# Gated graph layer: the term "bias times degree" moves from the matrix engine to GpSimd and the vector engine

## The chip, the cores and the metric

The program runs on one core of one Trainium2 chip. The metric is the device time of one execution in microseconds (us), and the number that counts is the median over several executions. Names of engines as the profile writes them: PE is the matrix engine (PEld its weight loads), DVE the vector engine, ACT the scalar engine, POOL GpSimd, SP the engine that issues most of the DMAs.

## The reference, cut to what matters

Four graph layers run one after the other over the same 2048 nodes with 256 features each: attention (L0), mean aggregation (L1), a gated layer with five steps (L2), and hard attention (L3). The change is in the gated layer, whose step is

```python
for _ in range(5):
    s_in = state @ in_W.T + in_b
    s_out = state @ out_W.T + out_b
    a_in = Af @ s_in
    a_out = Af.T @ s_out
    a = concatenate([a_in, a_out, state])
    r = sigmoid(a @ r_W.T + r_b)
    z = sigmoid(a @ z_W.T + z_b)
    joined = concatenate([a_in, a_out, r * state])
    h_hat = tanh(joined @ h_W.T + h_b)
    state = (1 - z) * state + z * h_hat
```

`Af` is the 2048 x 2048 matrix of zeros and ones. Since the adjacency is linear, `Af @ (state @ in_W.T + in_b)` is `(Af @ state) @ in_W.T` plus the row sums of `Af` (the degree) times `in_b`, and likewise for the columns with `out_b`. The kernel multiplies the weights of `in`, `out` and the gates together once, so that a step needs only the two neighbour sums of the state and one product with the joined weights. What is left of `in_b` and `out_b` is, for each of the 768 gate rows, a vector entry times the in-degree of the node plus another entry times its out-degree. That is the term that the change moves.

## The kernel before

The state is kept transposed, features on the 128 partitions (2 blocks of 128) and nodes along the free dimension, as two f16 parts, high and low. The nodes are cut into NC = 4 chunks of CH = 512. The gate rows are cut into GT = 6 tiles of 128: tiles 0 and 1 are r, 2 and 3 are z, 4 and 5 are h.

PE's order in one of the 5 steps is written by hand. For chunk j = 0, 1, 2 it first makes the neighbour sums of chunk j + 1 (`neighbour_sums`, line 988: 4 banks of PSUM, 32 matmuls each) and then the gates of chunk j (`gates`). Chunk 3 has no sums ahead of it, so the gates of chunk 2 and of chunk 3 follow each other directly. Then come the sums of chunk 0 for the next step. The first four steps are a hardware loop, the fifth is written out.

In `gates`, tile g accumulates in PSUM bank 4 + g % 3. First comes one matmul of the moved term (line 1382): 34 rows of `uv` (the two products of bias and gate weights, at rows 0, 1 and 32, 33) against 34 rows of `deg_rows` (the degrees), 512 columns. Then come 18 matmuls of 128 rows (line 1394) for tiles 0 to 3; tiles 4 and 5 have 12 first and 6 more at the end, after the r gate has been applied to the state (`rs`). Ahead of each tile PE waits for `gate_read`: the tanh of the tile three places before it has read the bank. Between tiles stand turns (line 1421): 8 transposes that bring a finished part of the new state back to nodes on partitions for the next step's sums. In chunk 2 they stand behind tiles 1, 2 and 3, in chunk 3 behind tiles 0, 2 and 3; each waits for `st_low` (the new state of its chunk) and for `sp_kept` (ACT has copied the turn before it out of its one bank). In the fifth step there are no turns; the gates of chunk 3 have blocks of 6 matmuls of the output layer (line 1459) between them.

ACT, in order: tanh of tiles 0 and 1 (line 1604), the high part of rs twice (line 1613), tanh of tiles 2 to 5, the high part of the new state twice (line 1624). The copy of a turn (line 1629) stands right behind the tanh of the tile that the turn follows.

DVE, in order, for chunk j: low parts of the sums of chunk j + 1 (line 1508), then `update`: s32 twice (line 1516), p twice (1522, waits for tanh 0 and 1), the low part of rs twice (1526), d, e, n for each of two blocks (1533, 1536, 1539; d waits for tanh 4 and 5), the low part of the new state twice (1543). All of `update` reads two tensors in SBUF. POOL has nothing to do in this layer.

The degrees are made once in the attention layer (`DegreeRows`), `uv` once in the load phase (`GatedWeights`), where it goes through the same scaling and splitting into two f16 parts as the weights; these parts are spilled to DRAM and reloaded behind the mean layer.

Of the kernel before, what the change touches and what calls it, by code (L numbers as in the profile page):

```python
# [18 lines left out]
P = 128  # L19
N = 2048  # L20
D = 256
NT = N // P
FT = D // P
# [28 lines left out]
class Chip:  # L52


    def __init__(self, nc, ctx, dram, out):
# [5 lines left out]
        self.pattern = ctx.enter_context(nc.sbuf_tensor("pattern", [P, 35], F16))  # L61
# [57 lines left out]
AT_FREE = 112 * KB + 28 * KB  # L119
AT_DEG = AT_FREE + 252 * KB // 4 + KB // 4  # L120
PARTS_BYTES = 27136
# [378 lines left out]
def attention_layer(c, S):  # L500
# [95 lines left out]
    with nc.Block() as block:  # L596
# [106 lines left out]
        def _(dve):  # L703
# [6 lines left out]
            nc.vector.memset(c.pattern[:, 1:34:32], 1.0).then_inc(pattern_made, 1)  # L710
# [240 lines left out]
class DegreeRows:  # L951
# [10 lines left out]
    def tensor(self, pe):  # L962
        for n, j in enumerate(self.chunks):
# [3 lines left out]
            for m, adj in enumerate(self.adjacency):  # L967
                for t in range(NT):
                    mm = self.nc.tensor.matmul(self.c.psum[0:34, bank, :], self.c.pattern[:, 1 - m:35 - m],
                                               adj[:, t, j * CH:(j + 1) * CH], start=(m == 0 and t == 0),  # L970
                                               stop=(m == 1 and t == NT - 1))
            mm.then_inc(self.made, 1)

    def keep(self, act, n):
        act.wait_ge(self.made, n + 1)
        j = self.chunks[n]
        self.nc.scalar.activation(self.rows[0:34, j * CH:(j + 1) * CH], self.c.psum[0:34, self.bank + n % self.banks, :],
# [17 lines left out]
def mean_layer(c, S):  # L995
# [25 lines left out]
    reloaded = sem("reloaded")  # L1021
# [3 lines left out]
    def sync(sp):  # L1025
# [160 lines left out]
    after.low, after.x_made, after.bias_kept, after.reloaded = low, x_made, bias_kept, reloaded  # L1186
    return after, sync, tensor, vector, gpsimd, scalar


class GatedWeights:  # L1190
# [6 lines left out]
    def __init__(self, c, S):  # L1197
        self.c, self.nc = c, c.nc
        self.NM = NM = (self.KT + 1) * self.G3
# [7 lines left out]
        self.io_b = c.view(AT_W + 26 * KB, [2 * FT, 34], F32)  # L1207
        self.io_col = c.view(AT_W + 26 * KB + 544, [2 * FT], F32)
# [3 lines left out]
        (self.loaded, self.io_zero, self.io_made, self.m_made, self.m_kept, self.uv_made, self.uv_kept, self.uv_zero,  # L1212
         self.uv_set) = (sem(n) for n in ("loaded", "io_zero", "io_made", "m_made", "m_kept", "uv_made", "uv_kept",
                                          "uv_zero", "uv_set"))

    def place(self, at):
        c = self.c
        self.m_hi, self.m_lo = c.view(at, [self.NM], F16), c.view(at + 10752, [self.NM], F16)
        self.o_hi, self.o_lo = c.view(at + 21504, [2 * FT * D], F16), c.view(at + 23552, [2 * FT * D], F16)
        self.uv = c.view(at + 25600, [self.G3], F16)  # L1220
# [14 lines left out]
    def tensor(self, pe):  # L1235
# [16 lines left out]
        pe.wait_ge(self.io_made, 8)  # L1252
        pe.wait_ge(self.m_kept, 12)
        for g in range(3):
            for k in range(2 * FT):
                mm = nc.tensor.matmul(c.psum[0:34, 4 + g, 0:D], self.io_b[:, k, :], self.wg[:, k, g * D:(g + 1) * D],
                                      start=(k == 0), stop=(k == 2 * FT - 1))
        mm.then_inc(self.uv_made, 1)

    def vector(self, dve):  # L1260
        nc, c, n = self.nc, self.c, 0
        nc.vector.memset(self.io_b, 0.0).then_inc(self.io_zero, 1)
        nc.vector.memset(self.uv, 0.0).then_inc(self.uv_zero, 1)
        nc.vector.memset(self.m32t[:, self.KT, :], 0.0).then_inc(self.uv_zero, 1)
        dve.wait_ge(self.io_zero, 1)
        dve.wait_ge(self.loaded, 96)
        for m in range(2):
            for k in range(FT):
                for at in (0, 32):
                    nc.vector.tensor_copy(self.io_b[:, FT * m + k, at + m:at + m + 1],  # L1270
                                          self.io_col[:, FT * m + k:FT * m + k + 1]).then_inc(self.io_made, 1)

        nc.vector.tensor_scalar(self.m32t[:, 2 * FT:self.KT, :], self.wg[:, 2 * FT:self.KT, :], 1.0 / STATE_SCALE, None,
                                ALU.mult).then_inc(self.uv_zero, 1)
# [10 lines left out]
        dve.wait_ge(self.uv_zero, 3)  # L1285
# [823 lines left out]
```

## Time and profile before

| | us |
|---|---|
| median of 3 runs | 2038.36 |
| lowest, highest | 2035.95, 2038.92 |
| the profiled execution | 2038.75 |
| its span in the trace | 2036.8 |

| engine | busy us (share of the span) |
|---|---|
| PE matmul | 1775.7 (87%) |
| DVE | 1016.5 (50%) |
| ACT | 844.2 (41%) |
| POOL | 89.0 (4%) |

The span is what the trace covers; the 1.95 us between it and the time of the same execution lie around it. The four layers follow each other: load and attention up to about 386 us, the mean layer to about 537 us, the gated layer to about 1633 us, hard attention to the end. The profile lists for each group of instructions how often it ran, how long one took and what its engine waited for ahead of it; the timeline lists instructions in order of time. The start of a matmul is measured, its end is modelled (each is shown with some 0.38 us), so that the pace of PE is read from start to start.

### The profile page before, as it was taken

How to read it: one execution, taken by the hardware profiler on the slowest of the kernel's cores; microseconds unless marked ns; L12 is line 12 of the kernel's file. 1: busy time of each engine (PE TensorE's matmuls, PEld its weight loads, DVE VectorE, ACT ScalarE, POOL GpSimd, SP SyncE). 2: the span in 40 equal slices, each digit the busy share in tenths (PEclk: the TensorE clock that was granted, in tenths of full speed). 3: DMA queues.
4: the chain of work that ended last, by engine and by line, in shares of the span. 5: the costliest groups of instructions: out<-in, count | busy, mean ns of one | idle time of the engine just before them, and what ended most of it. 6: DMA issues, size and time to landing. Idle time of an engine off the chain costs nothing. (4 is left out here: it accounts for less than half of the span.)

```text
span 2036.8 us, 32936 instructions
## 1 busy us (share of the span) xinstructions
PE 1775.7 (87%) x13440; PEld 947.7 (47%) x13440; DVE 1016.5 (50%) x1783; ACT 844.2 (41%) x818; POOL 89.0 (4%) x33
## 2 busy tenths in 40 slices
PE   5378999699999999999999999999999857666666
PEld 4248999355444444444444444444444423333333
DVE  5779987946122212112122302221222578999998
ACT  5639985411111221112111311131111346888887
POOL 2000000000000000000000000000000000323231
PEclk9579999899999999999999999999999968999999
DMA  8421110001000000000000000000000016655555
GB/s 314 162 86 44 44 45 3 24 1 72 1 1 0 1 1 1 1 1 1 1 1 1 1 1 1 1 1 1 1 0 1 1 44 131 114 113 108 112 112 108
DMA packets 152428, 84.25 MB, mean 41 GB/s; under 512 B 138856, under 2 KB 146664, under 8 KB 148968
## 3 DMA queue, kind: packets, MB, share of 16 engines
q1 hardware_dynamic: 152304, 82.42, 15.8%
q8 instruction: 100, 1.64, 0.3%
q14 instruction: 24, 0.20, 0.0%
HBM read 36.91 MB, written 5.64 MB: 21 GB/s over the span
## 5 line engine op out<-in xcount | busy, mean ns | idle before, releaser
L988 PE MATMUL psum<-arena 128*128 128x512 fp8e4 x2816 | 615.2, 380 | 8.1 <-DVE arena L1508 7.5
L1394 PE MATMUL psum<-arena 128*128 128x512 f16 x2160 | 487.0, 380 | 0.0
L988 PEld LDWEIGHTS psum<-arena 128*128 128x128 f16 x2816 | 275.1, 98 | 339.5 <-issue 12.1
L1394 PEld LDWEIGHTS psum<-arena 128*128 128x128 f16 x2160 | 201.6, 98 | 253.7 <-issue 27.2
L1948 DVE CUSTOM_DVE_ANT_0 arena<-psum,arena 128x1024 f32<-128x1024 f32 x256 | 302.0, 1249 | 2.5 <-issue 1.2
L1508 DVE SCALAR_TENSOR_TENSOR arena<-psum,arena 128x512 f16<-128x512 f32 x80 | 55.3, 692 | 436.2 <-ACT arena L1595 436.2
L2034 ACT ACTIVATE arena<-arena 128x2048 fp8e4<-128x2048 f32 x128 | 249.1, 1993 | 45.5 <-DVE arena L1948 45.5
L1848 PE MATMUL psum<-arena 128*128 128x512 f16 x512 | 162.1, 402 | 99.9 <-DVE arena L1948 93.6
L1604 ACT ACTIVATE arena<-psum,arena,scales 128x512 f32<-128x512 f32 x120 | 93.3, 777 | 368.6 <-PE psum L1394 368.6
L689 PE MATMUL psum<-arena 128*128 128x132 f16 x2048 | 191.3, 222 | 12.9 <-DVE arena L802 7.3
L1595 ACT ACTIVATE arena<-psum 128x512 f16<-128x512 f32 x80 | 47.8, 597 | 365.0 <-PE psum L988 365.0
L689 PEld LDWEIGHTS psum<-arena 128*128 128x128 fp8e4 x2048 | 187.0, 99 | 16.3 <-issue 16.3
L694 PE MATMUL psum<-arena 128*128 128x66 f16 x2048 | 190.6, 196 | 0.7 <-issue 0.7
L694 PEld LDWEIGHTS psum<-arena 128*128 128x128 fp8e4 x2048 | 185.8, 97 | 0.9 <-issue 0.9
L928 ACT ACTIVATE arena<-arena 128x2048 fp8e4<-128x2048 f32 x88 | 167.7, 1988 | 5.8 <-PE psum L689 5.8
L1533 DVE SCALAR_TENSOR_TENSOR arena<-arena 128x512 f32<-128x512 f32 x40 | 27.5, 688 | 273.1 <-ACT arena L1604 273.1
L1848 PEld LDWEIGHTS psum<-arena 128*128 (+1 forms) x512 | 30.3, 99 | 182.2 <-DVE arena L1948 95.3
L1862 PEld LDWEIGHTS psum<-arena 128*128 128x128 fp8e4 x2048 | 80.5, 100 | 37.4 <-issue 11.0
L1862 PE MATMUL psum<-arena 128*128 128x64 f16 x2048 | 84.1, 196 | 5.7 <-DMA arena<-arena 5.7
L1988 POOL TENSOR_SCALAR arena<-arena 128x2048 f32<-128x2048 f32 x14 | 76.1, 5435 | 281.6 <-ACT arena L2025 281.6
L1522 DVE SCALAR_TENSOR_TENSOR arena<-arena 128x512 f32<-128x512 f32 x40 | 27.7, 691 | 109.7 <-ACT arena L1604 109.7
L802 DVE TENSOR_TENSOR arena<-arena 128x1024 uint32<-128x1024 uint32 x64 | 75.9, 1218 | 4.2 <-ACT arena L928 4.0
(202 smaller groups left out, 1352.9 us busy)
## 6 DMA issues: line engine op xcount, KB each, us to landing
arena<-in_adj_dram SPq DMA_DIRECT2D x16, 1024.0 KB, 5.7
arena<-s_rows_dram SPq DMA_DIRECT2D x8, 1024.0 KB, 4.9
arena<-arena SPq DMA_DIRECT2D x48, 128.0 KB, 2.3
parts_dram<-arena SPq DMA_DIRECT2D x1, 3392.0 KB, 11.5
arena<-parts_dram SPq DMA_DIRECT2D x1, 3392.0 KB, 10.9
arena<-in_L_WgT_dram SPq DMA_DIRECT2D x1, 2304.0 KB, 14.9
arena<-in_x_dram SPq DMA_DIRECT2D x1, 2048.0 KB, 10.4
arena<-arena SPq DMA_TRANSPOSE x128, 3.0
```

The source lines that it names most:

```text
L689: mm = nc.tensor.matmul(o, buffer[:, t * P:(t + 1) * P], fg[:, u, j, 0:2, :, :].rearrange("p a b v -> p (a b v)"), start=(j == 0 and t % 3 ...
L694: last = nc.tensor.matmul(o[:, 2 * V:4 * V], a_cols[:, j, t * P:(t + 1) * P], fg[:, u, j, 2, :, :].rearrange("p b v -> p (b v)"), start=Fa ...
L802: nc.vector.tensor_tensor(pairs32[p], pairs32[p], a_cols32[:, p, :], ALU.bitwise_and).then_inc(edge_made, 1)
L928: nc.scalar.activation(pairs[p][:, j % 2, :], s_rep[:, n % 2, :], ACT.Sigmoid, scale=STEEP, bias=small["steep_d"][:, j, n:n + 1], saturate ...
L988: mm = nc.tensor.matmul(c.psum[:, bank, :], values[:, j, k * P:(k + 1) * P], moving[b // FT][:, j, chunk * CH:(chunk + 1) * CH], start=(j ...
L1394: mm = nc.tensor.matmul(bank, mp[b][:, k, g * P:(g + 1) * P], mov, start=False, stop=(last and n == total))
L1604: nc.scalar.activation(out[:, g % FT, :], c.psum[:, GB + g % 3, :], ACT.Tanh, bias=bias[:, g:g + 1], scale=scale).then_inc(gate_read, 1)
L1848: mm = nc.tensor.matmul(c.psum[:, 2 * (m % 3) + q, :], qs[:, k % H, bass.ds((2 * i + k // H) * P, P)], ks[:, k % H, col:col + CH], start=T ...
L1862: mm = nc.tensor.matmul(c.psum[:, 6 + u, 2 * HD * h:2 * HD * (h + 1)], marks_t[:, k % 4, t // 2, :, t % 2], values[:, t, h, :, :].rearrang ...
L1948: nc.vector.tensor_tensor_reduce(scores[:, k % 4, at], c.psum[:, 2 * (m % 3):2 * (m % 3) + 2, :].rearrange("p b n -> p (b n)"), mask[:, (k ...
L1988: nc.gpsimd.tensor_scalar(mask[:, t % 2, :], mask[:, t % 2, :], bias, None, ALU.min).then_inc(mask_ready, 1)
L2034: nc.scalar.activation(marks[:, n % 4, :], scores[:, n % 4, :], ACT.Exp, bias=best[:, n % 4, 1:2], scale=-1.0, saturate=False).then_inc(ma ...
```

## The change

PE no longer makes the term. In the load phase `uv` becomes a column: for each of the 12 (bias, tile) pairs one value per partition, made by 24 matmuls of one column and kept in a small tensor of its own. The weights that are scaled, split, spilled and reloaded lose their seventh block of 768 columns. In the mean layer SP stores the two degree rows to DRAM and, behind the reload of the weights, loads each of them spread over all 128 partitions. In the gated layer POOL makes for each gate tile in its order a share of 128 x 512 in three instructions (in-degree times a column, out-degree times a column, their sum), in two buffers in turn: share n waits until share n - 2 has been added. DVE adds the share to the PSUM bank of the tile, and the tanh waits for this add where it waited for PE. `p32` moves into the buffer of `th`.

```diff
@@ load phase: the term's weights
-        for g in range(3):
-            for k in range(2 * FT):
-                mm = nc.tensor.matmul(c.psum[0:34, 4 + g, 0:D], self.io_b[:, k, :], self.wg[:, k, g * D:(g + 1) * D],
+        for m in range(2):
+            for g in range(self.G3 // P):
+                at = self.G3 // P * m + g
+                for o in range(FT):
+                    mm = nc.tensor.matmul(c.psum[:, 4, at:at + 1], self.wg[:, FT * m + o, g * P:(g + 1) * P],
+                                          self.io_col[:, FT * m + o:FT * m + o + 1], start=(o == 0), stop=(o == FT - 1))
-        self.NM = NM = (self.KT + 1) * self.G3
+        self.NM = NM = self.KT * self.G3
@@ mean layer, SP
+        sp.dma_start(deg_dram, deg_rows[0:2, :]).then_inc(deg_stored, 16)
         sp.wait_ge(summed, FT * NC)
         sp.dma_start(S.weights.all, S.parts_dram).then_inc(reloaded, 16)
+        sp.wait_ge(deg_stored, 16)
+        for m, rows in enumerate((deg_rows, deg_out)):
+            sp.dma_start(rows, deg_dram[m, :].partition_broadcast(P)).then_inc(deg_spread, 16)
+        sp.wait_ge(deg_spread, 32)
@@ gated layer, PE
-                if 0 in kinds:
-                    nc.tensor.matmul(bank, uv[0:34, g * P:(g + 1) * P], deg_rows[0:34, j * CH:(j + 1) * CH],
-                                     start=first, stop=False)
@@ gated layer, DVE
+        def degree_share(s, j, g):
+            n = GT * (NC * s + j) + g
+            dve.wait_ge(share_made, n + 1)
+            dve.wait_ge(gate_done, n + 1)
+            bank = c.psum[:, GB + g % 3, :]
+            nc.vector.tensor_tensor(bank, bank, shares[:, g % 2, :], ALU.add).then_inc(shared, 1)
...
+            for g in range(FT):
+                degree_share(s, j, g)
+            for g in range(FT, 2 * FT):
+                degree_share(s, j, g)
             if between:
                 between()
+            for g in range(2 * FT, 3 * FT):
+                degree_share(s, j, g)
@@ gated layer, POOL
+    def gpsimd(pool):
+        pool.wait_ge(after.deg_spread, 32)
+        for n in range(STEPS * NC * GT):
+            j, g = n // GT % NC, n % GT
+            chunk, share = slice(j * CH, (j + 1) * CH), shares[:, n % 2, :]
+            if n >= 2:
+                pool.wait_ge(shared, n - 1)
+            nc.gpsimd.tensor_scalar(share, deg_in[:, chunk], uv[:, g:g + 1], None, ALU.mult).then_inc(parts_made, 1)
+            if n:
+                pool.wait_ge(share_made, n)
+            nc.gpsimd.tensor_scalar(out_share, deg_out[:, chunk], uv[:, GT + g:GT + g + 1], None, ALU.mult
+                                    ).then_inc(parts_made, 1)
+            pool.wait_ge(parts_made, 2 * n + 2)
+            nc.gpsimd.tensor_tensor(share, share, out_share, ALU.add).then_inc(share_made, 1)
@@ gated layer, ACT
-                act.wait_ge(gate_done, GT * (NC * s + j) + g + 1)
+                act.wait_ge(shared, GT * (NC * s + j) + g + 1)
```

PE, the first tiles of a chunk's gates, before: the one matmul of line 1382 stands ahead of each block of line 1394 (the register instructions of line 1367 are the wait for `gate_read`).

```order
2160 L1367 REGISTER_ALU
2161 L1382 MATMUL psum<-arena 128x512
2162 L1394 MATMUL psum<-arena 128x512 x18
2163 L1367 REGISTER_ALU
2164 L1382 MATMUL psum<-arena 128x512
2165 L1394 MATMUL psum<-arena 128x512 x18
```

The same place now, where line 1392 is the old line 1394.

```order
2159 L1368 REGISTER_ALU
2160 L1392 MATMUL psum<-arena 128x512 x18
2161 L1368 REGISTER_ALU
2162 L1392 MATMUL psum<-arena 128x512 x18
2163 L1368 REGISTER_ALU
2164 L1392 MATMUL psum<-arena 128x512 x18
```

Between two blocks of 18 (12 for tiles 4 and 5) only the wait is left.

DVE, `update` of one chunk from p on, before.

```order
500 L1522 SCALAR_TENSOR_TENSOR arena<-arena 128x512
501 L1520 REGISTER_ALU
502 L1521 REGISTER_ALU
503 L1522 SCALAR_TENSOR_TENSOR arena<-arena 128x512
504 L1526 SCALAR_TENSOR_TENSOR arena<-arena 128x512 x2
505 L1532 REGISTER_ALU
506 L1533 SCALAR_TENSOR_TENSOR arena<-arena 128x512
507 L1536 SCALAR_TENSOR_TENSOR arena<-arena 128x512
508 L1539 SCALAR_TENSOR_TENSOR arena<-arena 128x512
```

The same place now, where the lines 1529, 1533, 1544, 1547 and 1550 are the old 1522, 1526, 1533, 1536 and 1539, and line 1515 is the new add.

```order
521 L1515 TENSOR_TENSOR psum<-psum,arena 128x512
522 L1527 REGISTER_ALU
523 L1529 SCALAR_TENSOR_TENSOR arena<-arena 128x512
524 L1527 REGISTER_ALU
525 L1528 REGISTER_ALU
526 L1529 SCALAR_TENSOR_TENSOR arena<-arena 128x512
527 L1533 SCALAR_TENSOR_TENSOR arena<-arena 128x512 x2
528 L1512 REGISTER_ALU
529 L1515 TENSOR_TENSOR psum<-psum,arena 128x512 x3
530 L1512 REGISTER_ALU
531 L1515 TENSOR_TENSOR psum<-psum,arena 128x512
532 L1543 REGISTER_ALU
```

Two adds stand ahead of p (the second of them is the first row), four between the low part of rs and d; DVE takes them in this order, whatever is ready.

POOL, the shares of three tiles; nothing stood here before.

```order
33 L1605 TENSOR_SCALAR arena<-arena,uv 128x512
34 L1608 TENSOR_SCALAR arena<-arena,uv 128x512
35 L1611 TENSOR_TENSOR arena<-arena 128x512
36 L1605 TENSOR_SCALAR arena<-arena,uv 128x512
37 L1608 TENSOR_SCALAR arena<-arena,uv 128x512
38 L1611 TENSOR_TENSOR arena<-arena 128x512
39 L1605 TENSOR_SCALAR arena<-arena,uv 128x512
40 L1608 TENSOR_SCALAR arena<-arena,uv 128x512
41 L1611 TENSOR_TENSOR arena<-arena 128x512
```

Three instructions for each of the 120 tiles, 360 in all.

## Rows read from the trace of the kernel before

**Rows 1.** The page, busy time of each engine over the span.
```profile
PE 1775.7 (87%) x13440; PEld 947.7 (47%) x13440; DVE 1016.5 (50%) x1783; ACT 844.2 (41%) x818; POOL 89.0 (4%) x33
```
**Rows 2.** Windows inside the gated layer: stretch, length, busy (count) by engine, PEclk.
```profile
820.00:1020.00 200.00, 198.50 (x946) 88.27 (x945) 41.96 (x63) 42.30 (x59) 0.00 (x0) 1.00 0.00 1
```
**Rows 3.** Timeline of PE, gates of chunks 2 and 3: start, length, line, [idle before].
```profile
1131.97 5.35 PE L1394 MATMUL psum<-arena 128*128 128x512 f16 x24
1137.26 0.39 PE L1382 MATMUL psum<-arena 34*128 34x512 f16 x1
1137.57 4.06 PE L1394 MATMUL psum<-arena 128*128 128x512 f16 x18
1142.01 0.39 PE L1382 MATMUL psum<-arena 34*128 34x512 f16 x1
...
1159.17 5.35 PE L1394 MATMUL psum<-arena 128*128 128x512 f16 x24
1164.36 17.43 PE L988 MATMUL psum<-arena 128*128 128x512 fp8e4 x80
1181.63 0.61 PE L1421 MATMUL psum<-ident,arena 128*128 128x128 f16 x8
1182.07 3.62 PE L988 MATMUL psum<-arena 128*128 128x512 fp8e4 x16
```
**Rows 4.** The matmuls of line 1382 over the whole run: durations, first and last start.
```profile
L1382 PE MATMUL psum<-arena x120: 386/387/387, 564.7 to 1599.7; 34*128 34x512 f16 x120
```
**Rows 5.** Timeline of ACT and DVE in the same stretch as rows 3.
```profile
1136.88 0.69 DVE L1533 SCALAR_TENSOR_TENSOR arena<-arena 128x512 f32<-128x512 f32 x1 [14.56 <-ACT arena L1604]
1137.36 0.78 ACT L1604 ACTIVATE arena<-psum,arena,scales 128x512 f32<-128x512 f32 x1 [0.52 <-PE psum L1394]
1143.71 0.69 DVE L1522 SCALAR_TENSOR_TENSOR arena<-arena 128x512 f32<-128x512 f32 x1
1147.11 0.62 ACT L1613 ACTIVATE arena<-arena 128x512 f16<-128x512 f32 x1
1147.93 1.47 DVE L1526 SCALAR_TENSOR_TENSOR arena<-arena 128x512 f16<-128x512 f32 x2
1151.41 1.01 ACT L1629 ACTIVATE arena<-psum 128x1024 f16<-128x1024 f16 x1
```
**Rows 6.** POOL's instructions by line: count, busy us, mean ns, idle before.
```profile
L1988 POOL TENSOR_SCALAR arena<-arena 128x2048 f32<-128x2048 f32 x14 | 76.1, 5435 | 281.6 <-ACT arena L2025 281.6
L191 POOL CAST arena<-arena 128x2048 fp8e4<-128x2048 int32 x5 | 9.5, 1905 | 26.5 <-DMA arena<-in_adj_dram 26.5
```
**Rows 7.** DVE line 770 (least, median, most ns), then the timeline at its first instance.
```profile
L770 DVE TENSOR_TENSOR arena<-arena x8: 1215/1218/1251, 148.2 to 304.6; 128x1024 f32<-128x1024 f32 x8
...
148.10 0.30 POOL L895 COPY arena<-arena 128x128 f32<-128x128 f32 x1
148.22 1.25 DVE L770 TENSOR_TENSOR arena<-arena 128x1024 f32<-128x1024 f32 x1
```
**Rows 8.** PE behind a wait late in the layer: timeline, then a window.
```profile
1626.13 4.46 PE L1474 MATMUL psum<-arena 128*128 128x256 f16 x24 [2.72 <-DVE arena L1557]
...
1628.00:1631.00 3.00, 2.59 (x13) 1.47 (x10) 2.19 (x5) 0.00 (x0) 0.00 (x0) 0.59 0.00 0
```
**Rows 9.** Timeline of the load phase around the joined weights.
```profile
35.61 5.37 PE L1256 MATMUL psum<-arena 128*34 128x256 f32 x24
41.02 0.95 DVE L1286 COPY arena<-psum 34x768 f32<-34x768 f32 x1 [3.01 <-PE psum L1256]
42.00 5.75 DVE L463 TENSOR_REDUCE scales<-arena 128x1 f32<-128x5376 f32 x1
51.19 4.77 ACT L485 ACTIVATE arena<-arena,scales 128x5376 f16<-128x5376 f32 x1 [5.31 <-DVE scales L473]
56.08 5.82 DVE L477 SCALAR_TENSOR_TENSOR arena<-arena,scales 128x5376 f16<-128x5376 f32 x1 [2.73 <-ACT arena L485]
```
**Rows 10.** Window at the end of the gated layer; the third busy time is DVE's.
```profile
1610.00:1620.00 10.00, 7.34 (x55) 4.58 (x55) 9.65 (x24) 1.15 (x2) 0.00 (x0) 1.00 0.01 2
```

More of the change, by code:

```diff
@@ L119 @@
 AT_FREE = 112 * KB + 28 * KB
+AT_SMALL = AT_FREE + 251 * KB // 4
 AT_DEG = AT_FREE + 252 * KB // 4 + KB // 4
-PARTS_BYTES = 27136
+PARTS_BYTES = 22528
 def load_phase(c, S):
@@ L968, in tensor @@
                 for t in range(NT):
-                    mm = self.nc.tensor.matmul(self.c.psum[0:34, bank, :], self.c.pattern[:, 1 - m:35 - m],
+                    mm = self.nc.tensor.matmul(self.c.psum[0:2, bank, :], self.c.pattern[:, 1 - m:3 - m],
                                                adj[:, t, j * CH:(j + 1) * CH], start=(m == 0 and t == 0),
@@ L976, in keep @@
         j = self.chunks[n]
-        self.nc.scalar.activation(self.rows[0:34, j * CH:(j + 1) * CH], self.c.psum[0:34, self.bank + n % self.banks, :],
+        self.nc.scalar.activation(self.rows[0:2, j * CH:(j + 1) * CH], self.c.psum[0:2, self.bank + n % self.banks, :],
                                   ACT.Copy).then_inc(self.kept, 1)
@@ L1186, in mean_layer @@
     after.low, after.x_made, after.bias_kept, after.reloaded = low, x_made, bias_kept, reloaded
+    after.deg_spread = deg_spread
     return after, sync, tensor, vector, gpsimd, scalar
@@ L1334, in gated_layer @@
     s32 = c.view(F + 20 * KB, [FT, CH], F32)
-    tr, tz, th, p32 = (c.view(F + (24 + 4 * k) * KB, [FT, CH], F32) for k in range(4))
+    tr, tz, th = (c.view(F + (24 + 4 * k) * KB, [FT, CH], F32) for k in range(3))
+    p32 = th
     t32, tp = ([c.view(F + at * KB + 4 * k * KB, shape, dt) for at in (40, 52)]
@@ L1376, in gates, with factor @@
             passes(x_high, CB * (NC * s + j + 1))
-            def factor(g, kinds, first, last):
+            def factor(g, kinds, last):
                 bank, n = c.psum[:, GB + g % 3, :], 0
-                total = 3 * len(kinds) + (1 if 0 in kinds else 0)
-                if 0 in kinds:
-                    nc.tensor.matmul(bank, uv[0:34, g * P:(g + 1) * P], deg_rows[0:34, j * CH:(j + 1) * CH],
-                                     start=first, stop=False)
-                    n = 1
+                total = 3 * len(kinds)
+                first = 0 in kinds
                 for k in kinds:
@@ L1393, in factor @@
                         n += 1
-                        mm = nc.tensor.matmul(bank, mp[b][:, k, g * P:(g + 1) * P], mov, start=False,
+                        mm = nc.tensor.matmul(bank, mp[b][:, k, g * P:(g + 1) * P], mov, start=(first and n == 1),
                                               stop=(last and n == total))
```

68 lines of the change are left out of this document (30 added, 38 removed).

## The prediction

> **What bounds the kernel now.** I read the busy times first [rows 1]: PE has 87% of the span, DVE 50%, ACT 41%, POOL 4%. A mean says little about one layer, so the windows inside the gated layer come next [rows 2]: of 200 us PE is busy in 198.5 at a granted clock of 1.00, which is the full 2.4 GHz, while DVE has 42 and ACT 42. So this layer is bound by PE, and what leaves PE there shortens it until something else is late. The timeline of PE then gives the pace from start to start [rows 3]: 24 matmuls of line 1394 start at 1159.17 and the next line at 1164.36, 0.216 us each, with no gap at its end although PE's sequencer waits for semaphores there.
>
> **The matmuls that go.** There are 120 of them [rows 4]. One could price them at 0.216, like any matmul of 512 columns. The rows say more [rows 3]. From the start of the one at 1137.26 to the first of its 18 followers at 1137.57 it is 0.31, so 0.10 more than a matmul. And the 24 ahead of it start at 1131.97 and should end 5.19 later at 1137.16, but it starts at 1137.26: another 0.10. Behind a turn it is the same: 18 matmuls from 1137.57 take 3.89, a turn 0.44 (1181.63 to 1182.07), which makes 1141.90, and the matmul starts at 1142.01. One of them thus costs PE 0.42: 0.216 for its columns and 0.2 for going from 128 rows to 34 and back. Other borders between lines (1164.36) show no such gap. The sum is 120 x 0.42 = 50.4 us, all on the path, since PE bounds the layer.
>
> The rows show these gaps; the Trainium skill has a rule for them (TensorEngine Tiling (Array Packing), Key Properties): changing the tiling mode drains the engine, and 34 rows are no longer the mode of 128. With the rule the matmuls are worth the 50.4 of the rows, without it only 26.
>
> **The load phase.** The reduction, ACT's high part and DVE's low part of the joined weights lose 768 of 5376 columns [rows 9]: a seventh of 5.75, 4.77 and 5.82 is 0.82 + 0.68 + 0.83 = 2.3, and the copy of 0.95 shrinks to some 0.1. They follow each other, so 3.2 us come off that chain. Against it, 12 matmuls in 24 records (5.37 us) become 24 in 48 records with full weight loads. At the pace of before, 0.22 each, that is 10.6, so 5.2 more; if one column instead of 256 halves the pace, nothing more. Together -3.2 to +2.0; I take -0.6. The two spread loads on SP and the three small loads that are now queued behind them are issued right after the reload of the weights, during the mean layer's last products; the first share is wanted only after all sums of chunks 0 and 1, so I take 0.
>
> **The new adds.** 120 adds of 128 x 512 cost DVE 0.69 each like its other operations [rows 5], 83 us on an engine that is idle most of this time [rows 2]. They lengthen the way from PE to the tanh by one operation. Where sums precede the gates (chunks 0 to 2), 27 us lie between and nothing is late. At the very end it shows: DVE is busy 9.65 of 10 us there [rows 10] and d waits for one more add, in all about 1.2 us.
>
> The tight place is chunk 3, whose gates follow those of chunk 2 at once. Let 0 be the end of chunk 2's last tile, 1137.36 [rows 5]. DVE adds share 5 (0.7), then runs d, e, n twice, the low state and s32, which from the first d to p take 1143.71 - 1136.88 = 6.83, so share 0 of chunk 3 is added from 7.5 to 8.2 and tanh 0 (0.78) ends at 9.0. PE needs that bank for tile 3, three blocks of 3.89 and two turns of 0.44 later, at 12.6: 3.6 of slack. Tile 1 ends at 8.2, share 1 at 9.0, tanh 1 at 9.8, the second p (0.69) at 10.5, the high part of rs (0.62) at 11.1, its low parts (1.47) at 12.5. Only then share 2, 13.2; tanh 2, 14.0; the copy of the turn (1.01), 15.0. PE wants that copy for its next turn at 12.1 + 0.44 + 3.89 = 16.4. The slack is 1.4 us. **If POOL and DVE don't disturb each other, nothing stalls.**
>
> **What POOL costs.** Nothing in the trace is a POOL operation of 512 columns. A quarter of the CAST is 0.48, a quarter of TENSOR_SCALAR 1.36 [rows 6]. One share takes three, 1.4 to 4.1 us. By rate that fits: up to 24.5 us in a chunk of some 50. But POOL works just when DVE does. Between 0 and share 2, nine POOL operations must run (shares 0 and 1, whose buffers come free with the adds of shares 4 and 5, then share 2, whose buffer comes free with the add of share 0), and DVE runs 14 operations with both inputs in SBUF. There is one such overlap [rows 7]: line 770 reads two tensors in SBUF, takes 1.215 to 1.218 in the usual case and 1.251 in the one instance that started while POOL's COPY ran (it had 0.18 left). So there is a touch of 0.03 at the least; the lower bound is no wait at all. The upper bound is that each of the nine holds DVE up for its whole length h: the stall of a step is 9h - 1.4. With h = 0.48 it is 2.9, with 1.36 it is 10.8, with the middle, 0.92, it is 6.9. I take the middle with mutual exclusion, since the overlapped instance is the longest of its eight. The fifth step has blocks of 1.3 in place of turns and no copy to wait for, so it counts only at the upper end (about 3).
>
> **The sum.** -50.4 (PE) + 4 x 6.9 = 27.6 (four steps' stalls) - 0.6 (load) + 1.2 (end) = -22.2. The profiled execution took 2038.75, 0.4 above the median, and the terms are small against either; from the median 2038.36 it gives **2016.2 us**. With h = 0.48 it is -38.2, 2000.2.
>
> **Rivals.** *A: no disturbance.* The 0.03 [rows 7] is all there is. Then -50.4 - 0.6 + 1.2 = -49.8: 1988.6, and 1986 with the better end of the load phase. For it speaks that 0.03 is less than the 0.18 that POOL had left, against it that this instance stands out at all.
>
> The Trainium skill speaks against A (SBUF — State Buffer, Who interferes with whom): a DVE instruction with two SBUF inputs and a POOL instruction that reads SBUF exclude each other for the whole of an instruction. The trace [rows 7] shows at most a part of that. The rule would give the forecast or C, by POOL's durations. For the adding instruction another page (GPSIMD Engine Reference, Performance versus the Vector engine) gives 4.5 us at 2048 columns, by which it would be an estimated 1.1 at 512, inside the bounds.
>
> *C: the hand-over of chunk 2 to chunk 3 becomes the bound, slower than before.* POOL multiplies as slowly as line 1988 works (1.36) [rows 6], the add with its two inputs takes between that and double, 2.04, mean h 1.59. The stall of a step is 9 x 1.59 - 1.4 = 12.9, four make 51.6, the fifth adds 3. PE then also waits long enough to lose its clock: after 2.72 us without work it ran at a granted 0.59 for 3 us [rows 8], 1.2 us lost, two waits in each of four steps make 9.6. Sum: -50.4 + 54.6 + 9.6 - 0.6 + 1.2 = +14.4, 2052.8. It decides from the h at which stalls and clock eat the 50.4: 4(9h - 1.4) = 50.4 - 9.6 - 0.6 = 40.2, h = 1.27. For it speaks that line 1988 is the same kind of instruction with the same kind of operand; against it that it is a minimum in f32, and that CAST is far faster.
>
> *D: the matmuls are worth their columns only.* The 0.2 at each border belongs to the wait and stays. Then -26 in place of -50.4: 2040.6 with the forecast's stalls, 2013 without. Against it speaks the border at 1164.36, which has waits and no gap.
>
> **Chances.** Forecast (exclusion, h between 0.48 and 1.27; 1998 to 2038) 0.46; A 0.27; C 0.20; D 0.07. The range takes in A but for its best end and C up to its price: 1986 to 2052. A measurement can tell about 0.2%, 4 us, from no change. Faster by more: A, the forecast but for its slowest end, some of D: 0.71. Within: 0.10. Slower: 0.19.
>
> **What would show it.** Right: no gap between blocks of line 1392, 0.216 throughout; PE's new waits only in chunk 3, ahead of tile 3 and of the third turn, 3 to 11 us a step; DVE's operations in `update` longer than 0.69, or idle between them, while POOL runs; POOL's operations of 0.5 to 1.4 us. A shows as DVE unchanged beside POOL and PE without waits but for those it already had. C shows as POOL over 1.2 a piece and PEclk under 1.00 in each step; D as a gap of 0.2 at each tile. What would upset all of it: waits in chunks 0 to 2, or a load phase that moves by more than 3.

## The result, and the profile after

| | before | after |
|---|---|---|
| median of 4 runs, us | 2038.59 | 2002.09 |
| lowest, highest | 2035.95, 2038.92 | 2000.59, 2003.94 |
| the profiled execution | 2038.75 | 2001.81 |
| its span in the trace | 2036.8 | 1999.6 |

The changed kernel is faster: after over before is 0.9824, with a 95% interval from 0.9807 to 0.9841. The forecast was 2016.2; the measured time is 14.1 below it and inside the range from 1986 to 2052. It lies within 2 us of the forecast's own lower bound (2000.2, for h = 0.48), where h is the time for which one POOL instruction holds DVE up.

The page's busy times after the change answer [rows 1]: POOL has 567 us more, DVE 137 more, PE 48 less.

```profile
PE 1727.3 (86%) x13344; PEld 947.2 (47%) x13344; DVE 1153.2 (58%) x1891; ACT 842.6 (42%) x818; POOL 656.3 (33%) x393
```

The window answers [rows 2] (stretch, length, busy time and count of PE, PEld, DVE, ACT and POOL, then PEclk). PE is busy in 195.8 of 200 us where it was in 198.5, at an unchanged clock of 1.00.

```profile
820.00:1020.00 200.00, 195.78 (x954) 90.30 (x953) 74.21 (x94) 45.22 (x63) 113.54 (x72) 1.00 0.00 1
```

PE's timeline at the hand-over from chunk 2 to chunk 3 answers [rows 3]. Columns are start, length, line, and in brackets the idle time with its releaser. Line 1419 is the turn (the old 1421), line 1655 ACT's copy of a turn.

```profile
1107.83 8.80 PE L1392 MATMUL psum<-arena 128*128 128x512 f16 x40
1116.46 0.61 PE L1419 MATMUL psum<-ident,arena 128*128 128x128 f16 x8
1116.90 7.93 PE L1392 MATMUL psum<-arena 128*128 128x512 f16 x36
1125.94 0.61 PE L1419 MATMUL psum<-ident,arena 128*128 128x128 f16 x8 [1.10 <-ACT arena L1655]
1126.39 4.05 PE L1392 MATMUL psum<-arena 128*128 128x512 f16 x18
1132.04 0.61 PE L1419 MATMUL psum<-ident,arena 128*128 128x128 f16 x8 [1.60 <-ACT arena L1655]
1132.48 7.93 PE L1392 MATMUL psum<-arena 128*128 128x512 f16 x36
```

The reader is to see two things. Blocks of two tiles (x36) run through without a gap: the border between tiles costs nothing now. And ahead of the second and the third turn of chunk 3 PE waits, 2.7 us together as the trace counts it from the modelled ends. By the starts it is 3.0: 36 matmuls from 1116.90 at 0.216 each end at 1124.68 and the turn starts at 1125.94, 18 from 1126.39 end at 1130.28 and the turn starts at 1132.04. The table of PE's waits from 570 to 1520 us (in total, times, longest) has exactly these, two in each of four steps; the second line was there before the change too.

```profile
PE psum L1419 <- ACT arena L1655: 10.8, 8, 1.6
PE psum L989 <- DVE arena L1506: 6.0, 4, 1.5
```

What is behind these waits is in the timeline of DVE and POOL just ahead of them. It answers [rows 5, 7]. Lines 1544, 1547, 1550 are d, e, n; 1554 the low state, 1521 s32, 1515 the add of a share; 1605 and 1608 are POOL's two multiplications, 1611 its sum.

```profile
1112.35 1.57 POOL L1605 TENSOR_SCALAR arena<-arena,uv 128x512 f32<-128x512 f16 x1 [0.48 <-DVE psum L1515]
...
1113.45 0.68 DVE L1544 SCALAR_TENSOR_TENSOR arena<-arena 128x512 f32<-128x512 f32 x1
1113.89 1.68 POOL L1608 TENSOR_SCALAR arena<-arena,uv 128x512 f32<-128x512 f16 x1
1114.17 1.06 DVE L1547 SCALAR_TENSOR_TENSOR arena<-arena 128x512 f32<-128x512 f32 x1
1115.26 0.69 DVE L1550 SCALAR_TENSOR_TENSOR arena<-arena 128x512 f32<-128x512 f32 x1
1115.65 1.43 POOL L1611 TENSOR_TENSOR arena<-arena 128x512 f32<-128x512 f32 x1
1115.87 1.75 DVE L1544 SCALAR_TENSOR_TENSOR arena<-arena 128x512 f32<-128x512 f32 x1
1117.06 2.00 POOL L1605 TENSOR_SCALAR arena<-arena,uv 128x512 f32<-128x512 f16 x1
1117.66 1.06 DVE L1547 SCALAR_TENSOR_TENSOR arena<-arena 128x512 f32<-128x512 f32 x1
1118.76 0.69 DVE L1550 SCALAR_TENSOR_TENSOR arena<-arena 128x512 f32<-128x512 f32 x1
1119.04 2.36 POOL L1608 TENSOR_SCALAR arena<-arena,uv 128x512 f32<-128x512 f16 x1
1119.37 1.70 DVE L1554 TENSOR_TENSOR arena<-arena 128x512 f16<-128x512 f32 x2
1121.10 2.36 DVE L1521 TENSOR_TENSOR arena<-arena 128x512 f32<-128x512 f16 x2
```

A DVE operation that took 0.69 takes 1.06 beside the early part of a multiplication (0.37 more) and 1.75 when it starts beside the sum (1.07 more). POOL's own instructions are held up in turn: 1.56 becomes 2.00 or 2.36. Which of the two is held goes by when they start. Of the 120 operations d, e and n, the 38 that start 0.28 to 0.60 us into a multiplication take 1.06, the 57 that start 0.66 or more into one take 0.69 (as the one at 1115.26), and the 19 that start during a sum take 1.64 to 1.76. A DVE operation that was there first isn't held (the one at 1115.26 begins 0.39 ahead of the sum). By line (least, median, most ns):

```profile
L1605 POOL TENSOR_SCALAR arena<-arena,uv x120: 1559/1565/2527, 504.3 to 1561.5; 128x512 f32<-128x512 f16 x120
L1611 POOL TENSOR_TENSOR arena<-arena x120: 1259/1267/1653, 507.5 to 1565.7; 128x512 f32<-128x512 f32 x120
L1547 DVE SCALAR_TENSOR_TENSOR arena<-arena x40: 691/1061/1642, 587.2 to 1570.3; 128x512 f32<-128x512 f32 x40
L1515 DVE TENSOR_TENSOR psum<-psum,arena x120: 681/700/700, 566.2 to 1567.0; 128x512 f32<-128x512 f32 x120
```

The last line is as telling as the third: the adds, with one input in PSUM and one in SBUF, were never held up, though POOL was at work beside many of them.

### The profile page after: what moved, and what is told of

The parts are those of the page before. It is cut to its first block and busy times, and to the rows that moved or that the text cites. A ratio compares the mean times of both kernels' runs of the same rounds, so it can differ in the third digit from the quotient of the medians.

```text
span 1999.6 us, 33404 instructions
## 1 busy us (share of the span) xinstructions
PE 1727.3 (86%) x13344; PEld 947.2 (47%) x13344; DVE 1153.2 (58%) x1891; ACT 842.6 (42%) x818; POOL 656.3 (33%) x393
## 3 DMA queue, kind: packets, MB, share of 16 engines
q8 instruction: 100, 1.64, 0.3%
## 5 line engine op out<-in xcount | busy, mean ns | idle before, releaser
L1392 PE MATMUL psum<-arena 128*128 128x512 f16 x2160 | 473.2, 379 | 0.0
L989 PEld LDWEIGHTS psum<-arena 128*128 128x128 f16 x2816 | 274.8, 98 | 339.1 <-issue 11.2
L1605 POOL TENSOR_SCALAR arena<-arena,uv 128x512 f32<-128x512 f16 x120 | 213.9, 1783 | 558.1 <-DVE psum L1515 485.3
L1392 PEld LDWEIGHTS psum<-arena 128*128 128x128 f16 x2160 | 210.3, 98 | 249.2
L1875 PE MATMUL psum<-arena 128*128 128x512 f16 x512 | 161.7, 401 | 100.6 <-DVE arena L1975 94.1
L1515 DVE TENSOR_TENSOR psum<-psum,arena 128x512 f32<-128x512 f32 x120 | 83.1, 696 | 268.8 <-PE psum L1392 226.4
L1608 POOL TENSOR_SCALAR arena<-arena,uv 128x512 f32<-128x512 f16 x120 | 202.4, 1687 | 0.0
L690 PEld LDWEIGHTS psum<-arena 128*128 128x128 fp8e4 x2048 | 186.4, 99 | 16.3 <-issue 16.3
L695 PEld LDWEIGHTS psum<-arena 128*128 128x128 fp8e4 x2048 | 185.3, 97 | 2.3 <-issue 2.3
L1611 POOL TENSOR_TENSOR arena<-arena 128x512 f32<-128x512 f32 x120 | 155.7, 1297 | 10.0
```

Of the source, the lines that this page charges most:

```text
L690: mm = nc.tensor.matmul(o, buffer[:, t * P:(t + 1) * P], fg[:, u, j, 0:2, :, :].rearrange("p a b v -> p (a b v)"), start=(j == 0 and t % 3 ...
L695: last = nc.tensor.matmul(o[:, 2 * V:4 * V], a_cols[:, j, t * P:(t + 1) * P], fg[:, u, j, 2, :, :].rearrange("p b v -> p (b v)"), start=Fa ...
L989: mm = nc.tensor.matmul(c.psum[:, bank, :], values[:, j, k * P:(k + 1) * P], moving[b // FT][:, j, chunk * CH:(chunk + 1) * CH], start=(j ...
L1392: mm = nc.tensor.matmul(bank, mp[b][:, k, g * P:(g + 1) * P], mov, start=(first and n == 1), stop=(last and n == total))
L1605: nc.gpsimd.tensor_scalar(share, deg_in[:, chunk], uv[:, g:g + 1], None, ALU.mult).then_inc(parts_made, 1)
L1608: nc.gpsimd.tensor_scalar(out_share, deg_out[:, chunk], uv[:, GT + g:GT + g + 1], None, ALU.mult).then_inc(parts_made, 1)
```

## Where the time went, stretch by stretch

The timelines give four marks in every kernel: the first matmul of the gated layer's gates, the start of the first block of 12 matmuls of its first output product, which follows the gates of the fifth step directly (line 1459, now 1457), the first statistics operation of hard attention (line 283, now 284), and the end of the span. Each cell is the length of a stretch, with its difference from before. The kernels below the first two are the experiments of the next section.

| kernel | up to the first gates | gates and sums | end of the layer | hard attention |
|---|---|---|---|---|
| before | 564.71 | 1040.51 | 28.57 | 403.0 |
| after | 562.01 (-2.7) | 1001.74 (-38.8) | 33.38 (+4.8) | 402.5 (-0.5) |
| e1_no_term | 564.60 (-0.1) | 989.61 (-50.9) | 28.59 (0.0) | 402.7 (-0.3) |
| e2_full_rows | 564.49 (-0.2) | 1016.05 (-24.5) | 28.25 (-0.3) | 401.6 (-1.4) |
| e3_pool_idle | 566.46 (+1.8) | 989.61 (-50.9) | 29.63 (+1.1) | 402.5 (-0.5) |
| e4_write_only | 562.41 (-2.3) | 998.98 (-41.5) | 33.45 (+4.9) | 402.1 (-0.9) |
| e6_dve_only | 564.90 (+0.2) | 996.30 (-44.2) | 31.37 (+2.8) | 402.7 (-0.3) |
| e7_one_input | 562.74 (-2.0) | 995.98 (-44.5) | 34.01 (+5.4) | 402.3 (-0.7) |
| e8_three_buffers | 564.88 (+0.2) | 1001.75 (-38.8) | 29.60 (+1.0) | 402.7 (-0.3) |
| e9b_dve_ahead | 565.07 (+0.4) | 989.60 (-50.9) | 29.16 (+0.6) | 402.0 (-1.0) |

For the changed kernel: -2.7 - 38.8 + 4.8 - 0.5 = -37.2, which is the difference of the spans (1999.6 - 2036.8). The second column is the one to trust: e1, e3 and e9b, in which PE has none of the new waits, agree in it to 0.01 us, and so do the changed kernel and e8, which have the same ones (to 0.02). The first isn't: the changed kernel and the six from e3 on have the same load, attention and mean layers, and still spread from 562.0 to 566.5.

## The experiments

Kernels called "before with" or "changed with" differ from that kernel in nothing but the edit.

**1. What one of the 120 matmuls was worth (e1_no_term).** Before, without the term:

```diff
-                if 0 in kinds:
-                    nc.tensor.matmul(bank, uv[0:34, g * P:(g + 1) * P], deg_rows[0:34, j * CH:(j + 1) * CH],
-                                     start=first, stop=False)
```

> The kernel before with the 120 matmuls of line 1382 left out and nothing in their place (the bias times degree term is missing). Theory: each costs PE 0.42 us, 0.216 for its columns and 0.2 for going from 128 rows to 34 and back, so -50.4 us: 1988.2 from 2038.6, and blocks of 18 follow each other at 3.89 us with no gap. Rival: the 0.2 belongs to the wait for the bank and stays, then -26 us: 2012.6, and each block starts 0.2 late.

Measured: 1986.88 (1985.39 to 1987.42), ratio 0.975 (0.9733 to 0.9766). The stretch of gates and sums is 50.9 shorter, 0.424 for each of the 120. The matmuls cost their columns and 0.2 more, not the columns alone.

**2. Where the 0.2 comes from (e2_full_rows).** Before, with the term's matmul over 66 rows instead of 34, the added rows being zero (the attention layer makes the degree rows 66 wide for it, which lies outside the stretch of gates and sums):

```diff
-                    nc.tensor.matmul(bank, uv[0:34, g * P:(g + 1) * P], deg_rows[0:34, j * CH:(j + 1) * CH],
+                    nc.tensor.matmul(bank, uv[0:66, g * P:(g + 1) * P], deg_rows[0:66, j * CH:(j + 1) * CH],
```

> The kernel before with the same 120 matmuls, but over 66 rows instead of 34 (rows 34 to 65 are zero in the weights and in the degrees), so that nothing of the work or the order changes but the number of rows, which is now over 64 as in the neighbours. Theory (going between 34 and 128 rows costs 0.2 each time): each costs 0.216, -24.5 us, 2014 from 2038.6, no gap at either side. Rival (the gap belongs to a small matmul or to the wait ahead of it): no change, 2038.6.

Measured: 2011.76 (2011.12 to 2012.22), ratio 0.9873 (0.9857 to 0.989); gates and sums 24.5 shorter, which is 120 x 0.204. PE's timeline of this kernel, the same kind of place as [rows 3]:

```profile
1105.76 0.61 PE L1421 MATMUL psum<-ident,arena 128*128 128x128 f16 x8
1106.21 0.38 PE L1382 MATMUL psum<-arena 66*128 66x512 f16 x1
1106.43 4.05 PE L1394 MATMUL psum<-arena 128*128 128x512 f16 x18
1110.32 0.61 PE L1421 MATMUL psum<-ident,arena 128*128 128x128 f16 x8
```

From 1106.21 to 1106.43 is 0.22, where 34 rows had 0.31. Nothing waits on anything else than before, so the gap belonged to the change between 128 and 34 rows. The trace agrees here with the Trainium skill (TensorEngine Tiling (Array Packing), Key Properties), by which a change of tiling mode drains the engine. Some 70% of what the changed kernel gains could thus be had by widening one operand (2011.8 against 2002.1).

**3. Do POOL's instructions cause the waits (e3_pool_idle)?** Changed, with POOL making two shares and no more; DVE adds whatever lies in the buffers, and doesn't wait:

```diff
-            dve.wait_ge(share_made, n + 1)
+            dve.wait_ge(share_made, 2)
...
-        for n in range(STEPS * NC * GT):
+        for n in range(2):
...
-            if n >= 2:
-                pool.wait_ge(shared, n - 1)
```

> The changed kernel with POOL making only two shares at the start; DVE adds these two again and again and waits for POOL no more (the term is wrong in all tiles but the first two). Theory: PE's waits in chunk 3 (3.0 us in each of four steps) and DVE's wait for the last shares (some 3.8 of 4.9 us at the end) come from POOL, so both go: 2002.1 - 12.0 - 3.8 = 1986.3, and all of DVE's operations in the update take 0.69 again. Rival: the waits come from the adds themselves, which lengthen DVE's and ACT's way: 2002 to 1999.

Measured: 1988.44 (1986.47 to 1990.05), ratio 0.9757 (0.974 to 0.9773). The stretch of gates and sums is exactly as long as with no term at all, 989.61. So the 120 adds on DVE cost nothing in there, and the statement of the prediction that without disturbance nothing stalls holds. The end of the layer is 1.1 longer than before (forecast 1.2). The time is 2.1 above the 1986.3 expected, though both terms came as expected (12.1 and 3.8 less than the changed kernel); the profiled execution took 4.4 more up to the first gates. The whole 12.1 us between this and the changed kernel (1001.74 - 989.61) come from POOL at work, 3.0 in each of four steps.

**4. Reading or only being busy (e4_write_only)?** Changed, with each of POOL's shares replaced by nine memsets, which write SBUF and read nothing:

```diff
-            nc.gpsimd.tensor_scalar(share, deg_in[:, chunk], uv[:, g:g + 1], None, ALU.mult).then_inc(parts_made, 1)
...
+            for k in range(8):
+                nc.gpsimd.memset(share, 0.0).then_inc(parts_made, 1)
+                pool.wait_ge(parts_made, 8 * n + k + 1)
+            nc.gpsimd.memset(share, 0.0).then_inc(share_made, 1)
```

> The changed kernel with POOL's three operations for a share replaced by nine memsets of the same 128 x 512 buffer, each waiting for the one before it, so POOL is about as busy (some 0.5 us each, 4.5 to 5 a share) but reads nothing (the term is zero). Theory (what holds DVE is POOL's reading of SBUF): DVE's operations in the update take 0.69 throughout and PE's waits nearly go; only POOL's being late for the last shares stays: about 1988 to 1992. Rival (any POOL operation that is running holds DVE): DVE's operations are stretched as in the changed kernel and the time stays at 2000 to 2004.

Measured: 1999.85 (1999.19 to 2005.0), ratio 0.9824 (0.9808 to 0.9841). As a forecast of time the theory missed, as a statement on DVE it held. DVE's e takes 0.69 in all 40 cases; but nine memsets with their waits take 5.1 us a share, more than a tile of PE. First e (least, median, most), then a line of DVE's waits between 850 and 1500 us (in total, times, longest):

```profile
L1547 DVE SCALAR_TENSOR_TENSOR arena<-arena x40: 691/692/694, 589.2 to 1569.2; 128x512 f32<-128x512 f32 x40
```

```profile
DVE psum L1515 <- POOL arena L1608: 71.4, 25, 4.4
```

Late shares then give PE one wait of 2.2 a step, and the end +4.9. The experiment thus tells reading from writing, not a fast POOL from a slow one. The Trainium skill (SBUF — State Buffer, Who interferes with whom) says that a DVE instruction with two SBUF inputs contends with a POOL instruction that reads SBUF, and not with one that only writes it; this run agrees, 0.69 throughout.

**5. Is the hold the same for every POOL instruction (e7_one_input)?** Changed, with the sum of the two parts replaced by an instruction of one input:

```diff
-            nc.gpsimd.tensor_tensor(share, share, out_share, ALU.add).then_inc(share_made, 1)
+            nc.gpsimd.tensor_scalar(share, share, 1.0, None, ALU.mult).then_inc(share_made, 1)
```

> The changed kernel with the third of POOL's three instructions, the sum of the two parts (two inputs in SBUF, 1.26 us), replaced by a multiplication of the first part by 1 (one input). This leaves out the out-degree's part of the term. Theory, that a POOL instruction holds DVE up by an amount that goes with its kind (0.37 us for one input, 1.06 for two): DVE's operations are at 0.69 or 1.06 us and the ones of 1.4 and more are gone; POOL needs about 4.7 us a share instead of 4.4, so that shares are later. The holds of a step shrink from 4.0 to 9 x 0.37 - 1.4 = 1.9, the later shares give part of it back: 1997 to 2001. Rival, that DVE is held for a share of the POOL instruction's length whatever its kind: the third instruction is as long as before or longer, so the steps of 1.06 on DVE stay, and the time is 2002 to 2006.

Measured: 1996.76 (1995.66 to 1998.16), ratio 0.9799 (0.9782 to 0.9815), a touch below the theory's 1997 and well below the rival's 2002. The new third instruction is longer than the old (1.49 against 1.26) and yet holds DVE up less. POOL's third instruction, e and d, and behind them PE's waits from 570 to 1520 us:

```profile
L1611 POOL TENSOR_SCALAR arena<-arena x120: 1487/1488/1873, 508.1 to 1561.0; 128x512 f32<-128x512 f32 x120
L1547 DVE SCALAR_TENSOR_TENSOR arena<-arena x40: 691/693/1062, 587.8 to 1565.9; 128x512 f32<-128x512 f32 x40
L1544 DVE SCALAR_TENSOR_TENSOR arena<-arena x40: 677/681/1097, 587.1 to 1565.2; 128x512 f32<-128x512 f32 x40
```

```profile
PE psum L1419 <- ACT arena L1655: 5.6, 4, 1.4
```

Nothing of d or e is above 1.10 any more, and PE has one wait of 1.4 a step instead of two with 2.7. So the hold doesn't go by the length of POOL's instruction. It goes with its kind, and the number of inputs it reads is the likely reason; only one kind with two inputs was run. The traces show how long each kind holds. In this kernel all 42 of d, e and n that start 0.18 to 0.57 us into a POOL instruction are held (0.98 to 1.10), and all 72 that start 0.66 or more into one take 0.68 to 0.69: a POOL instruction of one input holds DVE up in about its first 0.6 us only. One of two inputs holds it nearly to its own end (in the changed kernel the sum at 1115.65 ends at 1117.08, and the d beside it ends 0.54 later). That it is DVE's second input which has to wait is only argued.

**6. Is it the number of POOL instructions that must run (e8_three_buffers)?** Changed, with a third buffer:

```diff
...
-            if n >= 2:
-                pool.wait_ge(shared, n - 1)
+            if n >= 3:
+                pool.wait_ge(shared, n - 2)
```

> The changed kernel with three buffers for shares in place of two; POOL's share n waits for the add of share n - 3. Same instructions, same work. Theory, that the stall is the number of POOL instructions that must run between the end of chunk 2 and the third share of chunk 3, times what each holds DVE up, less the slack: nine become six, 9 x 0.6 - 1.4 = 4.0 becomes 2.2, 1.8 less a step and 7 in four steps, and the last shares of the layer come earlier by up to 2.6: 1993 to 1997. Rival, that POOL's instructions only move, and hold DVE up as often within chunk 3: PE's two waits a step stay at 3.0 together and the time is 2000 to 2003.

Measured: 2001.0 (1999.64 to 2003.81), ratio 0.9822 (0.9805 to 0.9838). The theory fell and its rival is right: gates and sums are as long as in the changed kernel (1001.75 and 1001.74), with the same two waits.

```profile
1128.82 0.61 PE L1420 MATMUL psum<-ident,arena 128*128 128x128 f16 x8 [1.11 <-ACT arena L1656]
1129.26 4.05 PE L1393 MATMUL psum<-arena 128*128 128x512 f16 x18
1134.91 0.61 PE L1420 MATMUL psum<-ident,arena 128*128 128x128 f16 x8 [1.60 <-ACT arena L1656]
```

The stall isn't in what POOL must do there but in what it does: when chunk 2's shares are added, buffers come free and POOL fills them at once, three shares, nine instructions, as before, only for tiles one further on. What did change is the end of the layer. DVE's waits for POOL are gone altogether there, and +4.8 became +1.0. In the changed kernel one of them stood at the very end:

```profile
1566.95 0.70 DVE L1515 TENSOR_TENSOR psum<-psum,arena 128x512 f32<-128x512 f32 x1 [2.65 <-POOL arena L1611]
```

So 3.8 us of the changed kernel were shares that came too late in the last chunk. Of these 3.8 the profiled spans show only 0.7 (1999.6 and 1998.9), because this kernel's took 2.9 more up to the first gates; the medians are 1.1 apart, and whether the same lies behind that isn't shown, since the other executions left no trace.

**7. Without POOL (e6_dve_only).** Changed, with POOL idle and DVE adding both parts to the bank:

```diff
-            nc.vector.tensor_tensor(bank, bank, shares[:, g % 2, :], ALU.add).then_inc(shared, 1)
+            nc.vector.scalar_tensor_tensor(bank, deg_in[:, chunk], uv[:, g:g + 1], bank, ALU.mult, ALU.add
+                                           ).then_inc(share_made, 1)
+            dve.wait_ge(share_made, n + 1)
+            nc.vector.scalar_tensor_tensor(bank, deg_out[:, chunk], uv[:, GT + g:GT + g + 1], bank, ALU.mult, ALU.add
+                                           ).then_inc(shared, 1)
```

> The changed kernel without POOL's shares: DVE adds both parts of the term to the bank itself, in two operations a tile (column times in-degree plus bank, column times out-degree plus bank), each with one input in PSUM and one in SBUF; nothing else changes. Theory, that the stall comes from POOL reading SBUF beside DVE: every DVE operation of the update is back at 0.69 us and nothing waits for POOL; only DVE's own queue grows, by 0.7 for each of the four tiles that stand between the last tile of chunk 2 and the third share of chunk 3, 2.8 in all, of which 1.4 is slack: 1.4 a step instead of the 3.0 measured, and about 1.5 at the end of the layer. From the 1988.4 of the kernel whose POOL is idle: + 5.6 + 1.5 = 1995.5, between 1992 and 1998. Rival, that the adds into PSUM in DVE's queue are what is late and not POOL: with twice as many adds the stall grows beyond 3.0 a step, and the time is 2002 or more.

Measured: 1995.12 (1994.37 to 1997.5), ratio 0.979 (0.9773 to 0.9806), against the 1995.5 expected. Twice the adds on DVE, no shares on POOL, and 7 us less than the changed kernel. Each of the new instructions takes 0.76, PE waits 1.5 once a step, in gates and sums 1.7 by the table (the second add by line, then PE's waits from 570 to 1520 us):

```profile
L1518 DVE SCALAR_TENSOR_TENSOR psum<-arena,uv,psum x120: 756/756/757, 569.8 to 1562.3; 128x512 f32<-128x512 f16 x120
```

```profile
PE psum L1419 <- ACT arena L1647: 6.1, 4, 1.5
```

**8. The version that follows from it (e9b_dve_ahead).** The kernel of 7, with the shares of six tiles a step made beforehand, where DVE waits for PE anyway, and added with one instruction:

```diff
+        READY = {(2, 5): 3, (3, 0): 0, (3, 1): 1, (3, 2): 2, (3, 4): 0, (3, 5): 3}
...
+        def make_share(s, j, g):
+            share, chunk = shares[READY[j, g]], slice(j * CH, (j + 1) * CH)
+            nc.vector.tensor_scalar(share, deg_in[:, chunk], uv[:, g:g + 1], None, ALU.mult).then_inc(share_made, 1)
...
+                if j == 2:
+                    for at in ((2, 5), (3, 0), (3, 1), (3, 2)):
+                        make_share(s, *at)
```

> The kernel without POOL in which DVE adds both parts of the term itself, with six tiles of each step made differently: for tile 5 of chunk 2 and tiles 0, 1, 2, 4, 5 of chunk 3 DVE makes the share in SBUF beforehand (two operations, 0.7 each or less), where it waits for PE anyway, and adds it with one operation of 0.7 when the tile is done. Theory, that the 1.5 us that PE waits in each step of the kernel without POOL come from four more operations in DVE's queue between chunk 2 and the third share of chunk 3 (4 x 0.7 = 2.8, of which 1.4 is slack): with none of them more than in the kernel whose POOL is idle, PE's wait is gone, 4 x 1.5 = 6.0 less, and the end of the layer is up to 1.4 shorter: from 1995.1 to 1988 to 1990. Rival, that DVE's added work ahead of the low parts of chunk 3's sums (4 x 1.4 = 5.6) delays these and with them PE's next gates, or that the wait has another source: 1993 to 1997.

Measured: 1986.61 (1985.61 to 1990.2), ratio 0.9753 (0.9737 to 0.977). PE's waits at the turns are gone; only the old line is left in the table, and the window shows PE as busy as in [rows 2]:

```profile
PE psum L989 <- DVE arena L1507: 6.0, 4, 1.5
```

```profile
820.00:1020.00 200.00, 198.50 (x968) 91.80 (x967) 83.44 (x124) 45.12 (x63) 0.00 (x0) 1.00 0.00 1
```

It computes all of the term and takes 1986.61, the kernel that leaves the term out 1986.88, and gates and sums are as long in both (989.60 and 989.61): the term has become free. The theory held, and its 1988 to 1990 was a little too careful: gates and sums are 6.7 below experiment 7 (6.0 expected), the end of the layer 2.2 (1.4 expected at most). It is some 15 us below the changed kernel and 51 below the kernel before.

## Why the prediction was right, and what in it was not

**The bound.** Right. PE sets the pace of the layer, DVE's added 83 us of work cost nothing in it (experiment 3), and the clock stayed at 1.00.

**The matmuls, -50.4.** Right, with both of its parts: -50.9 measured, 0.2 of each 0.42 belonging to the change of rows (experiments 1 and 2). Rival D is out.

**The stalls, +27.6.** The term that was mis-sized. Where they stand was right: in chunk 3 alone, in four of five steps; they vanish when POOL is idle, and DVE isn't held up when POOL only writes. Their size was not: 12.1 measured, 3.0 a step in place of 6.9. With the prediction's own formula, 9h - 1.4 = 3.0, h is 0.49, the lower bound, though POOL's instructions are on average longer than the upper bound's 1.36 (1.56, 1.56 and 1.26). What failed is the step from POOL's durations to h, "the middle with mutual exclusion". The row behind the upper bound was a fair guide to how long POOL works, and a poor one to how long it holds DVE up. Exclusion for the whole of an instruction, the rule cited against rival A, isn't borne out for a multiplication: the one at 1113.89 runs to 1115.57, and an e that waited for that would take 2.09 from its start at 1114.17; it took 1.06. In the stretch shown above DVE is held up by 0.37 + 1.07 + 0.37 + 0.23 + 1.07, and by another 0.88 at the low part of rs: 3.99 in all or 0.44 for each of the nine, against the 3.0 that PE loses, so 1.0 of slack where the prediction had 1.4. The count of nine was right as a number and wrong as a reason (experiment 6): nine run there with three buffers too, where by that count six would do. One place was named wrongly: PE waits at the second turn, whose copy stands behind tanh 0, and not ahead of tile 3.

**The load phase, -0.6.** -2.7 in the profiled execution, inside the stated -3.2 to +2.0. Its parts, against [rows 9]: the matmuls 6.28 against 5.37, the copy of 0.95 now 0.17, the reduction 0.80 less, ACT's part 0.64 less, DVE's low part 0.80 less. The prediction left out the two copies of `uv` (0.35 each), now one instruction of 0.23. The sum is +0.91 - 0.78 - 0.80 - 0.64 - 0.80 - 0.47 = -2.6. But with the same code other executions gave -2.3 to +1.8 (the first column of the table), so the -0.6 stands nearer to the mean of them than the -2.7 does.

**The end, +1.2.** +4.8. The 1.2 is right for the added operation (+1.1 in experiment 3); missed was that POOL's last shares come late there (3.8, experiment 6). The prediction had compared 24.5 us of POOL's work with a chunk of 50; in the last chunk without sums POOL needs 4.4 us a share, and tiles are done 3.9 to 5.2 apart, the last two 1.3.

**The rivals.** A, no disturbance, would have been 1988.6. Experiment 3, where POOL is idle, takes 1988.4: the price was right, but there is a disturbance. C needed an h of 1.27. It had the length of POOL's instructions nearly right (1.59 on average, measured 1.46) and took this for the hold; PE's waits of 1.1 and 1.6 didn't touch the clock.

Together: -50.9 + 12.1 - 2.7 + 4.8 - 0.5 (hard attention) = -37.2, against -22.2 forecast. Of the 15.0 between, 15.5 are the stalls; the load phase (2.1), the matmuls (0.5) and hard attention (0.5) add to it, the end (3.6) takes off. The measured time lies as far from the forecast (14.1 below it) as from rival A's 1988.6 (13.5 above it), and the range of 66 us held both. That it landed inside says little; what speaks for the prediction is the places and causes that the experiments confirmed.

## What to carry to other kernels

Price a helper engine by what it keeps others from doing while it works, not by its busy time: POOL was busy for 113 of 200 us without harm except in some 16 us of each step (and at the layer's end), and a third buffer only moved such work. When the helper must work beside DVE, the kind of its instructions counts: by experiment 5 a longer one with one input cost less than a shorter one with two. Where the other engine has idle time, doing the work there alone (experiment 7), and ahead of the tight place (experiment 8), was cheaper than a second engine beside it. And a matmul of few rows among full ones should be priced with its borders: with 34 rows these cost as much as its columns, with 66 nothing.

## What the runs showed of the hardware that was not expected

- **The hold is partial, and goes by who starts when.** A DVE operation with two SBUF inputs (0.69 alone) took 1.06 when it started in about the first 0.6 us of a POOL multiplication of 1.56, still 0.69 when it started later in one, and up to 1.76 when it started in POOL's two-input sum of 1.26. With one input in PSUM it stayed at 0.70 throughout.
- **One-column matmuls with full weights are not cheap, and PE lost clock over them.** The window over them, first of the kernel before, then of the changed one (granted clock in the third column from the right, 1.00 and 0.74):

```profile
35.50:45.00 9.50, 7.38 (x60) 4.40 (x57) 6.24 (x3) 5.36 (x6) 0.26 (x1) 1.00 0.62 227
```

```profile
35.50:45.00 9.50, 9.50 (x84) 9.47 (x81) 5.40 (x3) 3.81 (x4) 0.53 (x1) 0.74 0.66 241
```

  PE had been at work on the transposes and on matmuls of 256 columns, and then for some 4.5 us on the one-column matmuls, before the clock fell: 1.00 from 39.5 to 40.0 us, 0.59 from 40.0 to 40.5, 0.50, the lower of its two levels, from 42. It kept on without a pause. In the kernel before it was still 1.00 at 46 us. The 48 records took 6.28 in the changed kernel and 8.06 in the kernel of experiment 6, whose window reads 0.71. That and a start 1.4 later are the 3 us by which profiled executions of the same load phase differ. What decides between them stays open; no run was made for it.
- **POOL's price didn't shrink quite in proportion to the columns.** A multiplication of 512 f32 columns took 1.49 (experiment 5), against 1.36 for a quarter of [rows 6], a minimum over 2048. Part of an instruction may not depend on its width; the same operation was not run at both widths.
